# Stages of an eight-layer block that follow each other with waits on the last product in place of barriers

### What does this kernel compute?

```python
x = x + windowed_latent_attention(layernorm(x), ctx, seg_ids)    # 9 context rows per query row
x = x + (gelu(round(layernorm(x) @ W1.T / 0.1) * 0.1)) @ W2.T     # lookup feed-forward
x = x + softmax(layernorm(x) @ ctx.T / 16, masked) @ ctx          # 1500 context rows
x = x + mixture_of_16_experts_top4(layernorm(x)) + shared
x = x + linear_attention(layernorm(x), ctx, relu features)
x = x + fp8_quantised_gated_feed_forward(layernorm(x))
x = x + full_attention_16_heads(layernorm(x), ctx)
x = x + mixture_of_8_experts_top2(layernorm(x)) + shared
```

### Which lines change?

The blocks give way to a small class that only writes each engine's program, so the barriers between stages are gone. Loads of a stage wait for the last product of the stage before; some products move to other PSUM banks, which keeps the next stage's first products off them. The semaphores of earlier stages are cleared by GpSimd alone during the first mixture of experts, and the linear attention waits for that. Further, the six index and mask tables are loaded ahead of the first weights; only the padding columns of the first attention's result are zeroed, and at the start; the VectorE part of the weight rounding is put one sequence earlier; and in the full attention ScalarE issues the first load of context rows, after the first turn of the weight loop. Stages not shown get the same two edits as those shown: the block becomes a Stage and `core.freed` is set at the end.

```diff
@@ -62,6 +62,28 @@
         self.base, self.n = 0, first + per_turn * turns
 
 
+class Stage:
+
+
+    def __init__(self, nc):
+        self.nc = nc
+
+    def sync(self, program):
+        program(self.nc.sync)
+
+    def gpsimd(self, program):
+        program(self.nc.gpsimd)
+
+    def tensor(self, program):
+        program(self.nc.tensor)
+
+    def scalar(self, program):
+        program(self.nc.scalar)
+
+    def vector(self, program):
+        program(self.nc.vector)
+
+
 class Core:
 
 
...
@@ -111,11 +135,10 @@
 
         self.stage_sems = []
 
-    def retire_sems(self):
-
-        self.nc.clear_and_free_semaphores(self.stage_sems)
-        self.nc.all_engine_barrier()
-        self.stage_sems = []
+    def retire_sems(self, pool, sems):
+
+        self.nc.clear_and_free_semaphores(sems)
+        pool.sem_inc(self.retired, 1)
 
     def open_memory_inputs(self, ctx):
 
...
@@ -264,8 +287,10 @@
 
     dram = core.dram
     stored = core.sem("stored")
-    with core.nc.Block(no_gpsimd_drain=True) as block:
+    if True:
+        block = Stage(core.nc)
         def write(eng, k):
+            eng.wait_ge(core.dve_step, core.dve_n)
             for b in range(k, B, 2):
                 eng.dma_start(dram["out"][b], core.x_rows[k * SP:k * SP + S, b // 2, :]).then_inc(stored, DMA)
 
...
@@ -400,15 +425,15 @@
         def _(sp):
             sp.dma_start(core.ident[:, :], dram["c_ident"]).then_inc(core.const_ready, DMA)
             load_rows(sp, 1)
+            for dst, src in ((seg_k, "seg_k"), (win_k, "c_win_k"), (seq_row, "c_seq_row"),
+                             (seg_r, "seg_r"), (win_r, "c_win_r"), (diag, "c_diag")):
+                sp.dma_start(dst[:, :], dram[src]).then_inc(idx_in, DMA)
             sp.dma_start(w_kvc_t[:, :], dram["w_kvc_t"]).then_inc(fold_in, DMA)
             sp.dma_start(w_kr2[:, :], dram["w_kr2"]).then_inc(fold_in, DMA)
             sp.dma_start(w_dq[:, :, :], dram["w_dq"]).then_inc(down_in, DMA)
             sp.dma_start(w_key[:, :, 0:KVC], dram["w_kvc"]).then_inc(fold_in, DMA)
             for dst, src in ((w_qr, "w_qr"), (rope_q, "c_rope_q")):
                 sp.dma_start(dst[:, :, :], dram[src]).then_inc(query_in, DMA)
-            for dst, src in ((seg_k, "seg_k"), (win_k, "c_win_k"), (seq_row, "c_seq_row"),
-                             (seg_r, "seg_r"), (win_r, "c_win_r"), (diag, "c_diag")):
-                sp.dma_start(dst[:, :], dram[src]).then_inc(idx_in, DMA)
             for dst, src in ((w_uv_t, "w_uv_t"), (w_o, "w_o")):
                 sp.dma_start(dst[:, :, :], dram[src]).then_inc(out_in, DMA)
 
...
@@ -685,6 +710,7 @@
             dve.memset(core.x_rows[:, :, :], 0.0).then_inc(zeroed, 1)
             dve.memset(core.minus_half[:, :], -0.5).then_inc(halves, 1)
             link(dve.memset(core.idle[:, :], 0.0))
+            link(dve.memset(lat[:, :, :].rearrange("p j (b s) -> p j b s", b=B)[:, :, :, S:SP], 0.0))
             dve.wait_ge(x_loaded, DMA * B)
             core.ln_vector(dve, link, k_ln)
             dve.wait_ge(idx_in, DMA * 6)
...
@@ -719,8 +745,6 @@
                                       rope_b[r, :].rearrange("p (n q) -> p n q", q=GQ), ALU.add) \
                         .then_inc(q_rot, 1)
                     dve.wait_ge(q_rot, 2 * j + k + 1)
-
-            link(dve.memset(lat[:, :, :], 0.0))
 
             def turned_table(b):
                 if b >= B:
...
@@ -815,10 +840,11 @@
         sem = core.sem
         w_in, up_mm, rounded, acted, out_mm = (sem("f_" + n) for n in
                                                ("weights_in", "up_mm", "rounded", "acted", "out_mm"))
-        block = ctx.enter_context(nc.Block(no_gpsimd_drain=True))
+        block = Stage(nc)
 
         @block.sync
         def _(sp):
+            sp.wait_ge(*core.freed)
             sp.dma_start(w1[:, :, :], dram["f_w1"]).then_inc(w_in, DMA)
             sp.dma_start(w2[:, :, :], dram["f_w2"]).then_inc(w_in, DMA)
             core.load_memory_inputs(sp)
...
@@ -842,7 +868,7 @@
             pe.wait_ge(acted, FT0)
             for i in range(PAIRS):
                 for f in range(FT0):
-                    ins = pe.matmul(ps[:, 6 + i // 2, (i % 2) * D:(i % 2 + 1) * D],
+                    ins = pe.matmul(ps[:, (7, 0)[i // 2], (i % 2) * D:(i % 2 + 1) * D],
                                     act_t[:, f, i * P:(i + 1) * P], w2[:, f, :],
                                     start=(f == 0), stop=(f == FT0 - 1))
                 if i % 2:
...
@@ -1337,8 +1365,8 @@
 
             for b in range(B):
                 n, second = b // 2, b % 2
-                sequence(b, each_tile={B - 4: peaks, B - 3: exponents(0), B - 2: exponents(EXPONENTS),
-                                        B - 1: exponents(2 * EXPONENTS)}.get(b))
+                sequence(b, each_tile={B - 5: peaks, B - 4: exponents(0), B - 3: exponents(EXPONENTS),
+                                        B - 2: exponents(2 * EXPONENTS)}.get(b))
                 if b + 1 < B:
                     split_context(b + 1, (b + 1) % 2)
                 if not second:
...
@@ -1376,10 +1405,12 @@
             "weights_in", "q_mm", "q_sb", "feat_mm", "feat_sb", "att_mm", "divided", "turned", "turned_sb",
             "out_mm"))
         loads = ((w_q[:, :, :], "l_w_q"), (w_o[:, :, :], "l_w_o"), (w_qf[:, :], "l_w_qf"), (b_q[:, :], "l_b_q"))
-        block = ctx.enter_context(nc.Block(no_gpsimd_drain=True))
+        block = Stage(nc)
 
         @block.sync
         def _(sp):
+            sp.wait_ge(core.retired, 1)
+            sp.wait_ge(*core.freed)
             for dst, src in loads:
                 sp.dma_start(dst, dram[src]).then_inc(w_in, DMA)
             sp.dma_start(b_v[:, :], dram["l_b_v"].partition_broadcast(P)).then_inc(w_in, DMA)
...
@@ -1392,6 +1423,7 @@
 
         @block.tensor
         def _(pe):
+            pe.wait_ge(core.retired, 1)
             core.keep_busy(pe, 11)
             core.ln_tensor(pe, k_ln)
             pe.wait_ge(core.ln_cols, core.cols_ready(k_ln))
...
@@ -1642,6 +1677,7 @@
                                            part[:, c, f * P:f * P + w], core.ident[:, :])
                 ins.then_inc(w_turned, 1)
                 n += 1
+            pe.wait_ge(core.ln_stats, k_ln + 1)
             core.keep_busy(pe, 24, bank=0)
             for i in range(PAIRS):
                 pe.wait_ge(x_quant, i + 1)
...
@@ -1887,10 +1925,8 @@
                 for s in range(WS):
                     sp.wait_ge(w_lo_ready, Z + (i - 1) * WS + s + 1)
                     weights(i * WS + s, s)
-            with sp.Fori(1, turns - 1) as i:
+            with sp.Fori(1, turns) as i:
                 next_weights(i)
-            context_rows(0)
-            next_weights(turns - 1)
             with sp.Fori(1, B) as b:
                 context_turned(b)
                 context_rows(b)
...
@@ -2121,6 +2157,9 @@
             split_weights(1, 0, 1)
             act.wait_ge(cleared, 2)
             turn(0, first=True)
+            act.wait_ge(t_hi_ready, Z + 2)
+            act.wait_ge(t_lo_ready, Z + 2)
+            act.dma_start(raw_r, dram["ctx_r"][0]).then_inc(raw_in, DMA)
             with hinted_loop(act, 1, turns - 1) as i:
                 turn(i)
             turn(turns - 1, last=True)
...
@@ -2416,6 +2457,12 @@
         @block.gpsimd
         def _(pool):
             core.ln_pool(pool, k_ln)
+            if shared_gate:
+                pool.wait_ge(w_in[0], DMA)
+                pool.wait_ge(up_mm, 1)
+                pool.wait_ge(silued, 1)
+                pool.wait_ge(product, 1)
+                core.retire_sems(pool, past_sems)
 
         @block.tensor
         def _(pe):
...
@@ -2773,8 +2821,6 @@
                 stage(core)
                 if stage is memory_attention_and_features:
                     memory.close()
-                if stage is moe_1:
-                    core.retire_sems()
         for stage in STAGES_B:
             stage(core)
         store(core)
```

More of the change, by code:

```diff
@@ L77, in __init__ @@
         self.ident = sb("ident", [P, P])
+        self.b_o = sb("b_o", [P, D])
         self.idle = sb("idle", [P, 512], BF16)
@@ L100, in __init__ @@
         self.fp8_rounded = self.sem("fp8_rounded")
+        self.retired = self.sem("retired")
         self.keep_sems()
@@ L791, in _ @@
             core.dve_n = link.n
+        core.freed = (out_mm, 2)
 FF0 = 1024
@@ L876, in _ @@
                 rows = core.x_rows[:, 2 * a:2 * a + 2, :].rearrange("p i d -> p (i d)")
-                link(dve.tensor_tensor(rows, rows, ps[:, 6 + a, :], ALU.add))
+                link(dve.tensor_tensor(rows, rows, ps[:, (7, 0)[a], :], ALU.add))
                 core.row_stats(dve, link, a)
             core.dve_n = link.n
+        core.freed = (out_mm, 2)
 NH2, HD2, FD2 = 16, 16, 64
@@ L1349, in _ @@
             core.dve_n = link.n
+        core.freed = (sum_turned, Z + B)
 def linear_attention(core):
@@ L1366, in linear_attention @@
         b_v = sb("b_v", [P, D])
-        b_o = sb("b_o", [P, D])
+        b_o = core.b_o
```

(11 more changed lines are left out.)

### What does the profiler show before the change?

How to read it: one execution, slowest core, us unless ns; L and a number is a source line. 1 busy time by engine, 2 the same in 40 slices (tenths; PEclk the granted TensorE clock), 3 DMA queues, 4 the chain that set the end, 5 groups by cost and what they waited for, 6 DMA issues and landing times. The chain is left out here.

```text
span 1631.0 us, 29120 instructions
## 1 busy us (share of the span) xinstructions
PE 1495.8 (92%) x11301; PEld 1274.0 (78%) x11306; DVE 1039.8 (64%) x1517; ACT 721.5 (44%) x1275; POOL 206.2 (13%) x210
## 2 busy tenths in 40 slices
PE   6897899999999499887789999999999999888998
PEld 3565677878788389765578999999999899787997
DVE  6684577779898566537665555555555555476665
ACT  2462254545454244332334444454444444454453
POOL 3420030000588400000000000000000000000000
PEclk9998899999999699989989999999999999998999
DMA  5213242121200233100320011011110120024331
GB/s 177 69 47 128 61 140 114 44 115 44 114 2 2 84 100 113 49 1 0 113 88 17 39 71 45 39 38 39 53 62 39 39 64 1 27 61 128 113 117 52
DMA packets 27784, 108.09 MB, mean 66 GB/s; under 512 B 5670, under 2 KB 7846, under 8 KB 23142
## 3 DMA queue, kind: packets, MB, share of 16 engines
q1 hardware_dynamic: 24198, 96.93, 17.6%
q0 software_dynamic: 2624, 7.77, 1.7%
q10 hardware_dynamic: 848, 1.77, 0.3%
HBM read 106.00 MB, written 0.46 MB: 65 GB/s over the span
## 5 line engine op out<-in xcount | busy, mean ns | idle before, releaser
L1995 PE MATMUL psum<-a_r_hi,a_p_store 125*128 125x256 f32 x1344 | 259.4, 279 | 1.5 <-issue 0.8
L2148 ACT CAST a_p_store<-psum 125x512 fp32r<-125x512 f32 x168 | 98.5, 586 | 288.4 <-PE psum L2011 286.3
L1995 PEld LDWEIGHTS psum<-a_r_hi,a_p_store 125*128 125x128 f32 x1344 | 216.0, 188 | 8.0 <-issue 1.0
L2282 DVE TENSOR_TENSOR a_p_store<-psum,a_p_store 125x512 fp32r<-125x512 f32 x168 | 116.2, 691 | 160.4 <-ACT a_p_store L2148 160.4
L1995 PE MATMUL psum<-a_r_lo,a_p_store 125*128 125x256 f32 x672 | 186.5, 278 | 0.0
L1194 ACT ACTIVATE c_feat<-psum 125x512 f32<-125x512 f32 x192 | 99.2, 603 | 96.7 <-PE psum L1093 94.5
L1995 PEld LDWEIGHTS psum<-a_r_lo,a_p_store 125*128 125x128 f32 x672 | 126.8, 189 | 6.3
L1972 PE MATMUL psum<-a_t_hi,a_q_hi 128*128 128x500 f32 x336 | 130.1, 443 | 0.1
L1332 DVE SCALAR_TENSOR_TENSOR c_w_all<-c_feat,c_mask_now,c_w_all 125x1024 f32<-125x1024 f32 x88 | 116.6, 1325 | 20.7 <-ACT c_feat L1194 17.6
L2260 DVE TENSOR_REDUCE a_neg_max<-psum 128x1 f32<-128x1500 f32 x56 | 96.4, 1721 | 26.3 <-DVE a_inv L2274 19.6
L2011 PE MATMUL psum<-ident,a_prob 128*125 128x128 f32 x672 | 101.7, 273 | 3.4 <-DVE a_p_store L2282 3.1
(11 more groups left out here) (351 smaller groups left out, 3621.3 us busy)
## 6 DMA issues: line engine op xcount, KB each, us to landing
m_w<-in_m_pack SPq DMA_DIRECT2D x64, 448.0 KB, 3.3
c_ctx_t<-in_ctx_t SPq DMA_DIRECT2D x8, 1500.0 KB, 7.0
c_ctx_r<-in_ctx_r SPq DMA_DIRECT2D x8, 1500.0 KB
a_raw<-in_ctx_t SPq DMA_DIRECT2D x8, 1500.0 KB
a_raw<-in_ctx_r SPq DMA_DIRECT2D x8, 1500.0 KB
a_w<-in_a_w SPq DMA_DIRECT2D x32, 256.0 KB, 2.7
w_o<-in_w_o SPq DMA_DIRECT2D x1, 2048.0 KB, 11.9
f_w<-in_f_w SPq DMA_DIRECT2D x2, 1024.0 KB, 6.8
```

The lines of the kernel that those rows point to most:

```text
L1995: ins = pe.matmul(ps[:, 7, 0:D], p[:, t, :], v[:, t, :], start=(t == 0 and m == 0), stop=(t == KT - 1 and m == 2))
L2148: act.copy(p_hi[:, 4 * u:4 * u + 4, :].rearrange("p t n -> p (t n)"), ps[0:KP, 6, :]).then_inc(p_hi_ready, 1)
L2282: dve.tensor_tensor(p_lo[:, p4, :].rearrange("p t n -> p (t n)"), ps[0:KP, 6, :], p_hi[:, p4, :].rearrange("p t n -> p (t n)").bitcast(F32 ...
```

### How fast was the old version?

| what | value |
| --- | --- |
| median of the runs | 1631.23 us (1630.98 to 1632.68) |
| the profiled execution's own time | 1632.84 us |
| its span in the trace | 1631.0 us |
| TensorE busy | 1495.8 us, 92% |
| VectorE busy | 1039.8 us, 64% |
| ScalarE busy | 721.5 us, 44% |
| GpSimd busy | 206.2 us, 13% |
| DMA | 108.09 MB, mean 66 GB/s |

### What was expected?

With TensorE busy 92% of the span, time could come only from gaps between stages and loads that starve it. The terms 5 + 2 + 5 + 12 + 2.6 + 3.4 + 8 summed to 38 us, so 1593 us, range 1584 to 1605.

### Did it help?

New time over old: 0.9754, so faster.

The changed kernel took 1592.14 us (median of four runs, 1590.34 to 1592.58) against 1631.95 us for the kernel before beside it: a ratio of 0.9754, 95% interval 0.9737 to 0.9771, some 40 us less. The profiled executions differ by 42.0 us (spans 1631.0 and 1589.0 us).

What follows compares the result with a forecast made beforehand.

Steps and rivals of the forecast that it cites:

- the start of the full attention: Boundary into the full attention: gap between the last statistics and the next norm, counted at 1.6 us.
- the context rows: Full attention's weight loop: rows on another queue, weights not held behind them, less than the full effect, 8 us.
- The first mixture of experts: Boundary into that stage: neither the barrier nor the rounding, one sequence earlier, holds VectorE any more, 12 us.
- a risk: First norm after GpSimd's reductions, already 7 us late, comes later still behind earlier loads; slower had chance 0.01.
- The first stage: First stage: index tables loaded first and the clearing removed from between last query and first key product, together 5 us.
- loading the index tables first: First stage: VectorE no longer waits for the tables and starts the rotary loop earlier, about 2.6 us.
- The clearing: First stage, between the last query and the first key product: without the 3.47 us clearing about 2.4 us go.
- Into the memory attention: Boundary into the memory attention: products no longer wait for the norm, ending TensorE's stand and lowered clock, 5 us.
- The lookup's weights: Boundary into the lookup stage: it waits for weights issued 2 us after the last product, 2 us.
- the linear attention: Boundary into the linear attention: it starts its loads 3.3 us sooner, 2.6 us.
- The quantised stage: Boundary into the quantised stage: gap between the last statistics and the next norm, 0.6 us.
- the last mixture: Boundary into the last mixture: gap between the last statistics and the next norm, 0.7 us.

### Why was the prediction right?

The forecast was 1593 us, from a sum of 38 us; the kernel took 1592.14 us, about 40 us less than before. The removed barriers and the earlier weight rounding do carry the gain, as was forecast. That the total came out within 2 us is in part luck: the start of the full attention was counted some 6 us too small and the context rows 2 to 5 us too large.

**The main cause.** Two things carry the gain. The blocks with their barriers between the stages cost 21 us: with all of them put back and every other edit kept, the kernel took 1610.05 us, a ratio of 0.9885 to the kernel before against 0.9754 without them. More than half of that, 11.5 us, sits before the full attention. And the earlier place of VectorE's share of the weight rounding is worth 12 to 14 us: with that edit alone undone and no barrier anywhere, the kernel took 1603.41 us (ratio 0.9843). The remaining gain is the shortened clearing in the first stage, 4.1 us by the traces and not tried alone, and the order of the context rows, 3 to 6 us.

**The first mixture of experts: size right, and the reason told by half.** The prediction read that VectorE stood 12.29 us at the barrier until GpSimd had done the last rounding, and counted 12 us for taking away barrier and late rounding together; the stretches into and through this stage gave 10.0 and 1.6. The barrier was not what held it, and it let VectorE go at 548.25 us, while the last rounding ran on to 549.58. Without barriers but with the rounding late, the norm's power still came at 538.86 us, right behind the last rounding, since it stands behind it in GpSimd's own order; in the changed kernel it comes at 527.06 us. The edit also has a price that was not counted: the memory attention itself became 2.4 us longer.

**The start of the full attention: a step that was missed.** The prediction listed 1.6 us for this barrier. It had seen that the norm's power came 7 us late there with GpSimd idle, and named it only as a risk. The changed kernel has it 0.1 us after its input, and a single plain barrier put before this stage brought back 7.6 us of lateness. The stretch from the quantised stage to the first score product fell by 11.4 us. A single barrier put back there took 7.3 us of it (as the end of a block around the stage before) or 8.4 us (as a plain barrier), one run each; the old load order alone took 3.1. The two do not simply add: with the blocks back around all stages and the new load order kept, the stretch was as long as before the change, 73.8 us, and the weight loop had a second wait, of 2.6 us.

**The context rows: right mechanism, size too large.** The 7.3 us wait was read as weights queued behind the 1.5 MB load, and 8 us were counted for giving the rows to another queue. With the old order alone put back that wait returned to the tenth, but the stretch grew by only 3.1 us and the median by 0.4%, because the new order leaves a wait of 3.1 us of its own and the clock then drops too: the granted clock was 0.83 in the ten microseconds that hold the wait. The weight loads fare only a little better: the four loads issued next after the rows landed a median of 10.2 us after their issue in the changed kernel and 11.9 us before, against a usual 2.7 us. The first of them had 10.1 us in place of 14.6, the last 8.5 in place of 9.2. They no longer stand behind the rows, but they share the DMA engines with them, which the prediction had named as its reason to take less than the full effect. The Trainium skill, DMA: Bandwidth & Descriptors, section Queues, rings and completion order, says that loads issued by SyncE and by ScalarE use rings of their own on the same 16 DMA engines, which take turns between the rings. By that rule a weight load can land ahead of the rows and is still slowed by them, and the trace agrees: the first weight load landed at 780.1 us, the last packet of the rows at 783.9.

**The first stage: the sum right, its parts not.** Of 5 us, 2.6 were for loading the index tables first. They bring nothing: with the tables back in their old place the first rotary product came at 24.4 us, with them first at 24.8. The term took VectorE's lateness as the whole wait and put the other side, the product that it waits for, at no change: the new order frees VectorE at 21.8 us in place of 24.3, but the first query products, on weights that now load later, end at 24.7 in place of 21.7. The clearing was counted at 2.4 us and gave 4.1: from the first turned row to the first output sum the trace shows 95.7 us before, and 91.6 us in each of the seven kernels with the changed clearing. The long clearing made a gap of 3.6 us on TensorE (1.15 now), and behind it the granted clock was lower and four key products took 3.61 us in place of 1.96; the two differences are 2.4 and 1.7 us.

**The other boundaries.** Into the memory attention 5 us were counted and 4.3 measured; the products start at once, but their fourth group waits 2.26 us for VectorE. The lookup's weights gave 2.6 us for 2 counted. In the linear attention 2.6 us were counted and the stretch fell by 4.6: the query products, which took 5.37 us behind a wait for loads, take 3.70 us now. This stage had two barriers ahead of it, its own and that of the semaphore clearing. With only its own back the stretch was 36.2 us, against 38.7 before and 34.1 to 36.0 in the six kernels with neither, so about half of the gain may be the second one's; that was not tried alone. The quantised stage gave its 0.6, the last mixture 0.6 for 0.7 counted, and the end 1.0 for 0.5.

**On the clock.** The extra gains in the first stage and in the linear attention have one form: a gap that goes takes with it the slow products behind it. The windows' lines of the first key products and of the linear attention's query products, before and then after (busy time of TensorE, its weight loads, VectorE, ScalarE and GpSimd, then the granted clock, DMA share and GB/s):

```profile
52.00:55.90 3.90, 3.64 (x5) 1.28 (x6) 0.20 (x1) 0.00 (x0) 2.50 (x3) 0.56 0.51 147
...
693.00:699.00 6.00, 5.64 (x10) 2.41 (x11) 0.00 (x0) 0.92 (x2) 0.00 (x0) 0.72 0.00 0
```

```profile
48.50:50.50 2.00, 1.91 (x5) 0.70 (x5) 0.00 (x0) 0.03 (x1) 1.39 (x3) 1.00 0.36 97
...
667.00:671.00 4.00, 3.95 (x9) 1.82 (x10) 0.00 (x0) 0.90 (x2) 0.00 (x0) 1.00 0.00 0
```

The granted clock was 0.56 and 0.72 behind the gaps and is 1.00 in the same work now. The Trainium skill, TensorE: Matmul & The Clock Gate, Part 1, gives two levels, 2.4 GHz when the engine has been busy and 1.2 GHz after idle time (a third is stated only for three or more busy cores of a die, and one core runs here); by that rule, a share between 0.5 and 1 is a mean over a stretch that held both, and the trace agrees with the lower level behind a gap.

**Why the power was late only there.** GpSimd's own queue shows it.
```profile
L221 POOLq MODIFY_POOL_CONFIG  x2: 11/11/11, 779.4 to 779.4; - x2
```

```profile
L244 POOLq MODIFY_POOL_CONFIG  x2: 11/11/11, 755.8 to 755.8; - x2
```

```profile
L244 POOLq MODIFY_POOL_CONFIG  x2: 83/83/83, 728.5 to 728.5; - x2
```

With a barrier in front the pair is issued only when the barrier opens, and in the four kernels that have one there the power starts 8.2 to 9.8 us behind the pair (779.4 to 788.11 us before the change, 755.8 to 764.93 with the plain barrier). In the four without one the pair comes directly behind the last reduction, 23 us or more before the power's input is there, and its time is hidden. The same pair costs time at the other change of kind, in both kernels: the first reduction starts 5.9 us behind it, which is 2.9 us after its input (733.08 against 730.22 us before the change). What GpSimd does in this time, and why it takes longer on the way back, no run shows.

### What carries over to other kernels?

When a stage boundary shows a long wait at a barrier, look at what the last engine was doing and what of the next stage stands behind it in its own program: if the next stage needs that engine, taking the barrier away frees nothing, and the work has to move earlier. Look too at what an engine has to prepare before its first operation behind a barrier: without the barrier it can do so while it waits for its input. Count a removed wait together with the slow products behind it, and count a moved load by the wait that the new order makes, not by the one it ends.

### What did the hardware show that was not expected?

One barrier of all engines before the full attention made an idle GpSimd start a small power operation 7.6 us after its input was there; without it the delay was 0.1 us. With a block around the stage before it was 6.7 us. At the six other boundaries of the kernel before, barrier and all, the power followed its input by about 0.1 us. What sets this boundary apart is the MODIFY_POOL_CONFIG pair behind the reductions over partitions: the power came 8.2 to 9.8 us behind it wherever a barrier held it back, and the first reduction came 5.5 to 6.0 us behind its own pair in all eight kernels.
